# Low part of the probabilities made in place in two arrival buffers, their fetches issued by SP instead of ScalarE

## The chip, the cores and the metric

The kernel runs on one core of a Trainium2 chip. The metric is the device time of one execution in microseconds (us), the median over runs. In the profile, PE is TensorE's matrix products, PEld its weight loads, DVE VectorE, ACT ScalarE, POOL GpSimd, SP SyncE, which only issues transfers. A name with q (ACTq, SPq) is the engine's queue of instructions, where transfers are issued.

## What is computed

The reference adds two layers to x (4 batches, 512 tokens, 512 features), cut here to what matters:

```python
x = x + L0(x, cond)      # block sums, a small softmax, a projection, LayerNorm
# L1(x, cond): the layer norm of x is scaled and shifted by cond, then
qkv = (x1 @ qkv_w + qkv_b).reshape(Bc, Tc, 3, H, DH)      # H = 16 heads of DH = 128
attn = jnp.einsum('bthd,bshd->bhts', q, k) * scale
attn = jax.nn.softmax(attn, axis=-1)
attn_out = jnp.einsum('bhts,bshd->bthd', attn, v).reshape(Bc, Tc, INNER)
x = x + gate1 * (attn_out @ out_w + out_b)
h = jax.nn.gelu(x2 @ ffn_w1 + ffn_b1, approximate=False)
x = x + gate2 * (h @ ffn_w2 + ffn_b2)
```

## The kernel before

Each operand of a large product is kept as two parts, HI, the value rounded to fp32r, and LO, the rest. Three products (HI x HI, HI x LO, LO x HI) make one. `product` emits them; a tile of 128 x 512 with one contraction of 512 takes 12 matrix instructions.

The attention runs over 64 heads n = 0 to 63, in 4 groups g of weights by 4 batches b by 4 heads h. TensorE's order is written out in `pe_order`: for each head K, Q (24 instructions), D (12: probabilities of head n-4 by V, giving O), S (12: the scores of head n). Behind every fourth head, from n = 7 on, stand V of the next batch and the output product Y of the last (96 instructions). From 64 on come H and Z, the two products of the feed-forward part, which use other buffers or the same ones again.

A head's probabilities travel like this. VectorE takes the negative row maximum (`neg_max`), ScalarE the exponential into `prob`, GpSimd scales by 1/sum (`normalise`), VectorE transposes 32 x 32 blocks in place ("turn", semaphore `turned`). Then the head goes through HBM, so that whole blocks change places: `send_out(n)` on SP stores it to `p_mid` in four transfers of 256 KB (semaphore `p_stored`), and `bring_back(n)` on ScalarE fetches it in four of 256 KB into `rawT` (`p_loaded`). "cut" on ScalarE rounds quarter j to `probT[:, HI, j]` (`c_hi`), and `low_part` on GpSimd subtracts: `probT[:, LO, j] = rawT - HI` (`c_lo`), which D of TensorE waits for. K, Q, V, O and x pass from PSUM likewise: ScalarE copies HI (line 796, 794), VectorE makes LO (line 1000, 998).

Each engine goes through its own list in order. ScalarE's and VectorE's lists are the order of TensorE's tiles with extra items put behind named tiles (`ACT_EXTRA`, `DVE_EXTRA`). On ScalarE, a head n is: K, Q, O of n-4, cut of n-3, exponentials of n, bring_back of n-2. The last waits for the stores of n-2 and, quarter by quarter, for `c_lo` of n-3, since there is one rawT.

SP's list is a loop over n: `send_out(n - 1)`, then `others(n)`, with the transfers that a head needs besides:

```python
if n in (3, 8, 12):
    keep_x(n // HG + (n < HG))      # x to HBM, 1 MB
if n in (4, 8, 12):
    first_use(n // HG)              # xT to HBM (2 MB), wait for x in HBM, initial sum (1 MB)
...
    for quarter in ((0, 1), (2,), (3,))[h]:
        load_xT(xT_mid[0], nb, quarter)      # 512 KB each, for the batch after this
if n % SLOTS == 12 and g < G - 1:
    load_raw(qkv_v[MK][g + 1], 4 * (g + 1))  # 1 MB of weights of the next group
```

GpSimd's list for head n is: low part of n-3, normalise of n, then a piece of the next weights, which it splits into HI and LO (lines 632, 634; `W`). It splits the first piece of the K weights of the next group at the end of heads 13, 29 and 45.

The functions that the diff touches follow, with the lines of the profile.

## Time and profile before

| what | value |
|---|---|
| median of 3 runs | 1556.91 us |
| lowest and highest of them | 1555.99 and 1561.11 us |
| the profiled execution | 1553.57 us |
| its span, first to last instruction | 1551.8 us |
| mean granted TensorE clock of it | 0.987 of full speed |
| TensorE busy | 1478.9 us, 95% of the span |
| VectorE busy | 883.8 us, 57% |
| ScalarE busy | 572.4 us, 37% |
| GpSimd busy | 777.5 us, 50% |

Busy time counts instructions that work on data, not those that issue transfers or wait. Idle time of an engine is put down to what ended it. Times of single rows are from the profiled execution, which lies 3.3 us below the median.

### The profile page before, as it was taken

To read this page: it belongs to the slowest core of one execution; us is meant where nothing else is said; L and a number is where in the kernel's file an instruction comes from. 1 tells how busy PE (TensorE), PEld (TensorE's weight loads), DVE (VectorE), ACT (ScalarE), POOL (GpSimd) and SP (SyncE) were. 2 spreads that over 40 slices of the span, in tenths; PEclk is the share of its full clock that TensorE was granted. 3 is DMA by queue.
4 is the path that set the end of the run, shared out by engine and by line. 5 is a ranking of instruction groups with operands and counts; after the bars stand their busy time and mean duration, and the time that the engine had idled before them with its cause. 6 is when DMAs were issued, how large, how long until landed. Compare 5 with 4: busy or idle time off the path is not lost.

```text
span 1551.8 us, 17898 instructions
## 1 busy us (share of the span) xinstructions
PE 1478.9 (95%) x6414; PEld 1187.0 (76%) x6414; DVE 883.8 (57%) x1573; ACT 572.4 (37%) x1166; POOL 777.5 (50%) x803
## 2 busy tenths in 40 slices
PE   4798899999999999999999999999999899999998
PEld 2276677778788888888888887887877788888887
DVE  5668677664554645546464454667756744333355
ACT  1045435453453634436354353534633221111110
POOL 2845738277663738748364873845655504122000
PEclk9899999999999999999999999999999999999999
DMA  9346766685845757666485585859377466323343
GB/s 325 135 143 159 230 183 161 182 259 162 241 124 152 187 146 209 189 191 171 128 204 157 155 252 152 207 143 244 99 248 223 160 226 230 108 92 126 109 129 102
DMA packets 217992, 273.31 MB, mean 176 GB/s; under 512 B 12320, under 2 KB 143456, under 8 KB 214824
## 3 DMA queue, kind: packets, MB, share of 16 engines
q1 hardware_dynamic: 181040, 205.05, 47.7%
q10 hardware_dynamic: 36864, 67.13, 12.9%
q8 instruction: 51, 0.84, 0.2%
q14 instruction: 37, 0.30, 0.1%
HBM read 175.60 MB, written 96.53 MB: 175 GB/s over the span
## 4 chain that ended last, share of the span: by engine, by line
PE 71%; DVE 12%; POOL 5%; ACT 5%; DMA 4%; issue 2%; ACTq 1%; SPq 0%; DVEq 0%; POOLq 0%
PE ps_m L1162 52%; PE ps_s L1162 17%; DMA rawT<-p_mid 4%; POOL probT L701 3%; ACT prob L846 2%; DVE stats L936 2%; DVE prob L1051 1%; ACTq L804 1%; DVE acc L963 1%; DVE QK L1000 1%; DVE raw L884 1%; DVE raw L960 1%; ACT probT L855 1%; POOL W L634 1%; ACT QK L796 1%
## 5 line engine op out<-in xcount | busy, mean ns | idle before, releaser
L701 POOL TENSOR_TENSOR probT<-rawT,probT 128x512 fp32r<-128x512 f32 x256 | 327.9, 1310 | 311.5 <-ACT probT L855 309.7
L1162 PE MATMUL ps_m<-xT,W 128*128 128x512 f32 x1536 | 360.6, 390 | 0.6 <-DVE xT L998 0.6
L1162 PEld LDWEIGHTS ps_m<-xT,W 128*128 128x128 f32 x1536 | 288.8, 188 | 62.1 <-DVE xT L998 2.3
L696 POOL TENSOR_SCALAR prob<-prob,row_inv 128x512 f32<-128x512 f32 x256 | 176.2, 705 | 84.8 <-DVE row_inv L1046 83.7
L1162 PE MATMUL ps_s<-QK 128*128 128x512 f32 x768 | 192.6, 397 | 15.1 <-DVE QK L1000 14.9
L1000 DVE SCALAR_TENSOR_TENSOR QK<-ps_m,cols,QK 128x512 fp32r<-128x512 f32 x128 | 94.5, 739 | 191.6 <-ACT QK L796 191.4
L846 ACT ACTIVATE prob<-ps_s,neg_max 128x512 f32<-128x512 f32 x256 | 172.6, 688 | 56.5 <-DVE neg_max L1041 56.5
L796 ACT ACTIVATE QK<-ps_m,cols 128x512 fp32r<-128x512 f32 x128 | 85.5, 689 | 284.2 <-PE ps_m L1162 230.6
L1162 PE MATMUL ps_m<-probT,V 128*128 128x512 f32 x768 | 185.9, 390 | 1.4 <-POOL probT L701 1.4
L1162 PEld LDWEIGHTS ps_s<-QK 128*128 128x128 f32 x768 | 143.5, 190 | 54.2 <-DVE QK L1000 25.2
L1162 PE MATMUL ps_m<-W,O 128*128 128x512 f32 x768 | 179.6, 392 | 4.3 <-DVE V L998 4.3
L1162 PE MATMUL ps_m<-W,xT 128*128 128x512 f32 x768 | 177.4, 389 | 2.9 <-POOL W L634 2.9
L1162 PE MATMUL ps_s<-xT,W 128*128 128x512 f32 x768 | 176.7, 389 | 0.0
L1162 PEld LDWEIGHTS ps_m<-W,O 128*128 128x128 f32 x768 | 144.7, 189 | 35.7 <-DVE V L998 5.2
L1162 PEld LDWEIGHTS ps_m<-W,xT 128*128 128x128 f32 x768 | 143.9, 188 | 34.0 <-issue 4.1
L1162 PEld LDWEIGHTS ps_m<-probT,V 128*128 128x128 f32 x768 | 143.6, 188 | 32.9 <-POOL probT L701 3.1
L1051 DVE STREAM_TRANSPOSE prob<-prob 128x512 f32<-128x512 f32 x256 | 165.4, 684 | 4.7 <-POOL prob L696 4.6
L1162 PEld LDWEIGHTS ps_s<-xT,W 128*128 128x128 f32 x768 | 144.1, 188 | 29.9
L855 ACT CAST probT<-rawT 128x512 fp32r<-128x512 f32 x256 | 146.9, 619 | 46.9 <-DMA rawT<-p_mid 45.4
L1041 DVE TENSOR_REDUCE neg_max<-ps_s 128x1 f32<-128x512 f32 x256 | 162.7, 677 | 0.2
L864 ACT ACTIVATE prob<-ps_s,cols 128x512 f32<-128x512 f32 x64 | 44.0, 690 | 264.9 <-PE ps_s L1162 260.8
L632 POOL TENSOR_SCALAR W<-raw 128x512 fp32r<-128x512 f32 x96 | 65.6, 683 | 151.0 <-DMA raw<-in_L_cond_ffn_w 116.3
(135 smaller groups left out, 1329.7 us busy)
## 6 DMA issues: line engine op xcount, KB each, us to landing
p_mid<-prob SPq DMA_DIRECT2D x256, 256.0 KB, 4.8
rawT<-p_mid ACTq DMA_DIRECT2D x256, 256.0 KB, 5.4
xT<-xT_mid SPq DMA_DIRECT2D x96, 512.0 KB, 6.6
xT_mid<-xT SPq DMA_DIRECT2D x8, 2048.0 KB, 7.4
raw<-in_L_cond_qkv_w SPq DMA_DIRECT2D x12, 1024.0 KB, 6.0
raw<-in_L_cond_ffn_w SPq DMA_DIRECT2D x8, 1024.0 KB, 9.0
acc<-in_x SPq DMA_DIRECT2D x4, 1024.0 KB, 8.0
ada_raw<-in_L_cond_ada_w SPq DMA_DIRECT2D x4, 1024.0 KB, 10.5
```

The costliest lines, as they stand in the source:

```text
L632: nc.gpsimd.tensor_scalar(hi, src, 1.0, 1.0, ALU.mult, ALU.mult).then_inc(w_hi, 1)
L696: nc.gpsimd.tensor_scalar(prob_tile(n, t), prob_tile(n, t), row_inv[:, t:t + 1], 1.0, ALU.mult, ALU.mult).then_inc(norm_done, 1)
L701: nc.gpsimd.tensor_tensor(probT[:, LO, j, :], rawT[:, j, :], f(probT[:, HI, j, :]), ALU.subtract).then_inc(c_lo, 1)
L796: nc.scalar.activation(dst, bank, ACT.Identity, bias=bias).then_inc(hi_done, 1)
L846: nc.scalar.activation(prob_tile(n, t), by_block(ps_s[:, t, :]), ACT.Exp, bias=neg_max[:, t:t + 1], accum_out=row_sum[:, t:t + 1]).then_in ...
L855: nc.scalar.copy(probT[:, HI, j, :], rawT[:, j, :]).then_inc(c_hi, 1)
L864: nc.scalar.activation(x4[:, j, :], four[j], ACT.Gelu, bias=cols[:, 3 * H + 4 * (n // B) + j:3 * H + 4 * (n // B) + j + 1]) \
L936: link(v.bn_stats(stats[:, i, :], src))
L1000: v.scalar_tensor_tensor(out=dst, in0=bank, scalar=bias, in1=f(hi_part), op0=ALU.add, op1=ALU.subtract).then_inc(m_free, 1)
L1041: v.tensor_reduce(neg_max[:, t:t + 1], ps_s[:, t, :], axis=AX_X, op=ALU.max, negate=True).then_inc(max_done, 1)
L1051: v.transpose(prob_tile(n, t), prob_tile(n, t)).then_inc(turned, 1)
L1162: last = mm(out_ap, stationary(a, k), moving(c, k), start=(k == 0 and n == 0), stop=(k == last_k - 1 and n == len(PAIRS) - 1))
```

## The change

`probT` gets a third part: HI as before, and two arrival buffers 1 + n % 2 in place of LO and rawT. The fetch lands in the arrival buffer of its head; cut reads it there; `low_part` subtracts HI from it in place, and D reads it as the low part. rawT is gone, with the same sum of memory; where it served once more, for x of batch 3 on its way back, a part of `prob` serves.

`bring_back` stands on SP now, in the loop behind `send_out(n - 1)` and ahead of `others(n)`, for head n - 2. Its waits are `p_stored` of its head, `m_done` of O of the head two before it (the last reader of that arrival buffer) and, quarter by quarter, `c_hi` of the head before it.

```diff
--- before.py
+++ after.py
@@ -130,7 +130,6 @@
 
 ACT_EXTRA, DVE_EXTRA = {}, {}
 for _n in range(NH):
-    put(ACT_EXTRA, ("S", _n + 2, TT - 1) if _n + 2 < NH else ("H", 0, 2 * (_n - NH + 2) + 1), ("back", _n))
     put(ACT_EXTRA, ("Q", LAG - 1) if _n == 0 else ("O", _n - 1), *[("cut", _n, j) for j in range(TT)])
     _next = clump_tiles(_n)[1][:2] if clump(_n) else (("K", _n + 1), ("Q", _n + 1))
     put(DVE_EXTRA, ("S", _n, 2), ("inv", _n, 0))
@@ -226,18 +225,17 @@
         proj_rows = Wk_sb[0:B, 0, :]
         att_sb = Wk_sb[:, 1, 0:KT * B]
         V = sb("V", [P, 2, TT, 512], F32R)
-        probT = sb("probT", [P, 2, TT, S], F32R)
+        probT = sb("probT", [P, 3, TT, S], F32R)
         later = ExitStack()
         O = sb("O", [P, 2, HG, S], F32R, stack=later)
         later.close()
         xx_in = sb("xx_in", [P, 2, TT, D])
         QK = sb("QK", [P, 2, 2, S], F32R)
-        rawT = sb("rawT", [P, TT, S])
         hid0 = W[:, MK]
         cond_sb = proj[0:B, :]
 
         def hid(u):
-            return hid0 if u == 0 else (probT, V)[u % 2]
+            return hid0 if u == 0 else (probT[:, 0:2], V)[u % 2]
 
         ps_s = ctx.enter_context(nc.psum_tensor("ps_s", [P, 4, 512], F32))
         ps_m = ctx.enter_context(nc.psum_tensor("ps_m", [P, 4, 512], F32))
@@ -250,6 +248,10 @@
         def prob_tile(n, t):
 
             return prob[:, n % 2].rearrange("p (s i c) -> p s i c", s=S // SQ, i=TT)[:, :, t, :]
+
+        def arrival(n):
+
+            return 1 + n % 2
 
         def by_block(ap):
             return ap.rearrange("p (s c) -> p s c", c=SQ)
@@ -382,7 +384,7 @@
             return (x4 if b == 0 else raw)[:, i, :]
 
         def x_back_buf(b):
-            return raw if b < 3 else rawT
+            return raw if b < 3 else prob[:, (NH - 1) % 2].rearrange("p (i d) -> p i d", i=TT)
 
         block = ctx.enter_context(nc.Block())
 
@@ -426,6 +428,18 @@
                 for q in range(TT):
                     sp.dma_start(p_mid[n % SLOTS_D, :, :, q, :].rearrange("s k e -> k s e"),
                                  prob[SQ * q:SQ * q + SQ, n % 2].rearrange("p (s e) -> p s e", s=S // SQ)).then_inc(p_stored[n % 2], 16)
+
+            def bring_back(n):
+
+                sp.wait_ge(p_stored[n % 2], 16 * TT * (n // 2 + 1))
+                if n > 1:
+                    sp.wait_ge(m_done, AT[("O", n - 2)] + 1)
+                for j in range(TT):
+                    if n:
+                        sp.wait_ge(c_hi, TT * (n - 1) + j + 1)
+                    sp.dma_start(f(probT[:, arrival(n), j, :]),
+                                 p_mid[n % SLOTS_D, TT * j:TT * j + TT].rearrange("s k q e -> (s k) (q e)")) \
+                        .then_inc(p_loaded[j], 16)
 
             sp.dma_start(cond_sb, cond).then_inc(small_loaded, 16)
             sp.dma_start(bias_rows[0:48, :], qkv_b.rearrange("(r c) -> r c", c=P)).then_inc(small_loaded, 16)
@@ -529,16 +543,20 @@
 
             for n in range(1, NH):
                 send_out(n - 1)
+                if n > 1:
+                    bring_back(n - 2)
                 if n == NH - 5:
                     sp.wait_ge(xx_stored, 16)
                     load_x_back(1)
                 others(n)
             send_out(NH - 1)
+            bring_back(NH - 2)
+            bring_back(NH - 1)
             sp.wait_ge(res_done, TT * 2)
             load_gate(3, 2)
             sp.wait_ge(raw_free, R_MLP + 2)
             load_x_back(2)
-            sp.wait_ge(c_lo, TT * NH)
+            sp.wait_ge(p_stored[(NH - 1) % 2], 16 * TT * NH // 2)
             load_x_back(3)
             store_xT(1, 1)
             init_acc(1, ffn_b2)
@@ -698,8 +716,8 @@
 
             def low_part(n, j):
                 pool.wait_ge(c_hi, TT * n + j + 1)
-                nc.gpsimd.tensor_tensor(probT[:, LO, j, :], rawT[:, j, :], f(probT[:, HI, j, :]),
-                                        ALU.subtract).then_inc(c_lo, 1)
+                low = probT[:, arrival(n), j, :]
+                nc.gpsimd.tensor_tensor(low, f(low), f(probT[:, HI, j, :]), ALU.subtract).then_inc(c_lo, 1)
 
             def used(*tile):
                 pool.wait_ge(m_done, AT[tile] + 1)
@@ -795,15 +813,6 @@
                 else:
                     nc.scalar.activation(dst, bank, ACT.Identity, bias=bias).then_inc(hi_done, 1)
 
-            def bring_back(n):
-
-                act.wait_ge(p_stored[n % 2], 16 * TT * (n // 2 + 1))
-                for j in range(TT):
-                    if n:
-                        act.wait_ge(c_lo, TT * (n - 1) + j + 1)
-                    act.dma_start(rawT[:, j, :], p_mid[n % SLOTS_D, TT * j:TT * j + TT].rearrange("s k q e -> (s k) (q e)")) \
-                        .then_inc(p_loaded[j], 16)
-
             mods = [0]
 
             def modulate(stage, b, k, bank):
@@ -845,14 +854,12 @@
                         act.wait_ge(p_stored[n % 2], 16 * TT * (n // 2))
                     nc.scalar.activation(prob_tile(n, t), by_block(ps_s[:, t, :]), ACT.Exp, bias=neg_max[:, t:t + 1],
                                          accum_out=row_sum[:, t:t + 1]).then_inc(exp_done, 1)
-                elif kind == "back":
-                    bring_back(n)
                 elif kind == "cut":
                     j = tile[2]
                     act.wait_ge(p_loaded[j], 16 * (n + 1))
                     if n and j == 0:
                         act.wait_ge(m_done, AT[("O", n - 1)] + 1)
-                    nc.scalar.copy(probT[:, HI, j, :], rawT[:, j, :]).then_inc(c_hi, 1)
+                    nc.scalar.copy(probT[:, HI, j, :], f(probT[:, arrival(n), j, :])).then_inc(c_hi, 1)
                 elif kind == "H":
                     j = tile[2]
                     at = 4 * n + j
@@ -1244,7 +1251,7 @@
                         pe.wait_ge(m_free, AT[("V", g, b, j)] + 1)
                     pe.wait_ge(c_lo, TT * n + j + 1)
                     last = product(bank, lambda a, k: V[:, a, k, P * h:P * h + P],
-                                   lambda c, k: probT[:, c, k, :], j, j + 1, TT)
+                                   lambda c, k: probT[:, arrival(n) if c else HI, k, :], j, j + 1, TT)
                     if j == TT - 1:
                         last.then_inc(m_done, 1)
                 elif kind == "H":
```

SP's list at n = 12, before: the stores of head 11, then the transfers that `first_use` and the others issue, then the stores of head 12. Names are out<-in; brackets hold the semaphores waited for.

```order
L427 DMA p_mid<-prob 32x16x128 [waits turned]
L427 DMA p_mid<-prob 32x16x128 x3
L466 DMA x_mid<-acc 128x2048 [waits x_new]
L393 DMA xT_mid<-xT 128x4096 [waits m_free]
L404 DMA acc<-in_L_cond_out_b 128x4x512 [waits hat_done,x_stored]
L397 DMA xT<-xT_mid 128x1024 [waits m_done,xT_stored0]
L397 DMA xT<-xT_mid 128x1024
L401 DMA raw<-in_L_cond_qkv_w 128x4x512 [waits raw_free]
L427 DMA p_mid<-prob 32x16x128 [waits turned]
L427 DMA p_mid<-prob 32x16x128 x3
```

The same place after, to the stores of head 12:

```order
L429 DMA p_mid<-prob 32x16x128 [waits turned]
L429 DMA p_mid<-prob 32x16x128 x3
L440 DMA probT<-p_mid 128x512 [waits c_hi,m_done,p_stored0]
L440 DMA probT<-p_mid 128x512 [waits c_hi] x3
L480 DMA x_mid<-acc 128x2048 [waits x_new]
L395 DMA xT_mid<-xT 128x4096 [waits m_free]
L406 DMA acc<-in_L_cond_out_b 128x4x512 [waits hat_done,x_stored]
L399 DMA xT<-xT_mid 128x1024 [waits m_done,xT_stored0]
L399 DMA xT<-xT_mid 128x1024
L403 DMA raw<-in_L_cond_qkv_w 128x4x512 [waits raw_free]
L429 DMA p_mid<-prob 32x16x128 [waits turned]
L429 DMA p_mid<-prob 32x16x128 x3
```

The fetches of head 10 (line 440) stand between the stores of head 11 and everything else of this head; those of head 11 follow the last row shown.

ScalarE's list from the exponentials of head 4 (`prob,row_sum`) to the cuts of head 2, before:

```order
L846 ACTIVATE prob,row_sum<-ps_s,neg_max 128x16x32 [waits p_stored0,max_done]
L846 ACTIVATE prob,row_sum<-ps_s,neg_max 128x16x32 [waits max_done] x3
L804 DMA rawT<-p_mid 128x512 [waits c_lo,p_stored0]
L804 DMA rawT<-p_mid 128x512 [waits c_lo] x3
L796 ACTIVATE QK<-ps_m,cols 128x512 [waits m_done] x2
L796 ACTIVATE O<-ps_m,cols 128x512 [waits m_done]
L855 CAST probT<-rawT 128x512 [waits m_done,p_loaded0]
L855 CAST probT<-rawT 128x512 [waits p_loaded1]
L855 CAST probT<-rawT 128x512 [waits p_loaded2]
L855 CAST probT<-rawT 128x512 [waits p_loaded3]
```

And after:

```order
L855 ACTIVATE prob,row_sum<-ps_s,neg_max 128x16x32 [waits p_stored0,max_done]
L855 ACTIVATE prob,row_sum<-ps_s,neg_max 128x16x32 [waits max_done] x3
L814 ACTIVATE QK<-ps_m,cols 128x512 [waits m_done] x2
L814 ACTIVATE O<-ps_m,cols 128x512 [waits m_done]
L862 CAST probT<-probT 128x512 [waits m_done,p_loaded0]
L862 CAST probT<-probT 128x512 [waits p_loaded1]
L862 CAST probT<-probT 128x512 [waits p_loaded2]
L862 CAST probT<-probT 128x512 [waits p_loaded3]
```

The four fetches with their waits for `c_lo` and `p_stored` are gone from between the exponentials and the copies of K and Q; the cuts read `probT`. TensorE's and VectorE's lists keep their order.

## Rows read from the trace of the kernel before

**Rows 1.** Page: the span and the chain that ended last, by engine.

```profile
span 1551.8 us, 17898 instructions
...
PE 71%; DVE 12%; POOL 5%; ACT 5%; DMA 4%; issue 2%; ACTq 1%; SPq 0%; DVEq 0%; POOLq 0%
...
```

**Rows 2.** Windows: us, busy us of each engine (instructions), TensorE's granted clock, DMA share, GB/s.

```profile
...
84.00:1240.00 1156.00, 1118.19 (x4902) 913.50 (x4903) 697.52 (x1303) 517.98 (x1083) 684.20 (x702) 0.99 0.66 182
170.00:185.00 15.00, 11.97 (x39) 8.53 (x38) 11.21 (x19) 8.30 (x19) 12.55 (x13) 0.77 0.81 219
...
```

**Rows 3.** Waits: engine line waited for, us in total, times, longest us.

```profile
...
ACT QK L796 <- POOL probT L701: 32.0, 22, 2.0
...
ACT QK L796 <- issue: 21.5, 12, 3.7
...
PE ps_s L1162 <- DVE QK L1000: 14.9, 16, 2.5
...
PE ps_m L1162 <- POOL W L634: 2.9, 3, 1.0
...
PE ps_m L1162 <- POOL probT L701: 1.4, 4, 0.5
...
```

**Rows 4.** Chain, 112 to 215 us: start us, us, what.

```profile
...
152.40 5.01 POOL probT L701 x4
157.43 12.48 DMA rawT<-p_mid
...
173.93 0.70 ACT QK L796
...
```

**Rows 5.** Timeline of TensorE, 112 to 183 us: start, us, what, [idle before <- releaser].

```profile
...
116.67 0.73 PE L1162 MATMUL ps_s<-QK 128*128 128x512 f32 x2 [1.04 <-DVE QK L1000]
117.98 2.55 PE L1162 MATMUL ps_s<-QK 128*128 128x512 f32 x10 [0.58 <-DVE QK L1000]
...
175.46 5.95 PE L1162 MATMUL ps_s<-QK 128*128 128x512 f32 x12 [2.51 <-DVE QK L1000]
...
```

**Rows 6.** Groups of instructions: shape and count | busy us, mean ns | idle before.

```profile
...
L701 POOL TENSOR_TENSOR probT<-rawT,probT 128x512 fp32r<-128x512 f32 x256 | 327.9, 1310 | 311.5 <-ACT probT L855 309.7 <-POOL W L634 1.2
...
L667 POOL TENSOR_TENSOR acc<-acc,wide 128x512 f32<-128x512 f32 x16 | 20.4, 1291 | 1.6 <-DVE prob L953 1.6
...
```

**Rows 7.** Timeline of SP, 284 to 325 us.

```profile
...
290.70 1.36 SPq L466 DMA_DIRECT2D x_mid<-acc  x1
...
301.20 2.08 SPq L401 DMA_DIRECT2D raw<-in_L_cond_qkv_w  x1
314.78 3.63 SPq L427 DMA_DIRECT2D p_mid<-prob  x4
...
```

**Rows 8.** DMA issues, 290 to 315 us: count, KB each, median us to landing.

```profile
...
raw<-in_L_cond_qkv_w SPq DMA_DIRECT2D x1, 1024.0 KB, 17.4
...
```

**Rows 9.** Timeline of ScalarE, 296 to 350 us.

```profile
...
303.90 2.17 ACT L855 CAST probT<-rawT 128x512 fp32r<-128x512 f32 x4
...
325.94 2.56 ACT L855 CAST probT<-rawT 128x512 fp32r<-128x512 f32 x4 [0.18 <-DMA rawT<-p_mid]
...
```

**Rows 10.** ScalarE's fetch issues, line 804: ns of one issue min/median/max, and landing.

```profile
...
L804 ACTq DMA_DIRECT2D rawT<-p_mid x256: 326/444/1652, 127.8 to 1176.8; - x128
...
DMA to landing us min/median/max: 2.4/5.4/12.5
```

**Rows 11.** Chain, 600 to 740 us.

```profile
...
648.82 8.15 DMA rawT<-p_mid
...
```

**Rows 12.** Timeline of a plain head, 600 to 662 us.

```profile
...
644.73 3.38 SPq L427 DMA_DIRECT2D p_mid<-prob  x4
...
645.42 5.05 POOL L701 TENSOR_TENSOR probT<-rawT,probT 128x512 fp32r<-128x512 f32 x4 [1.12 <-ACT probT L855]
...
652.10 2.88 PE L1162 MATMUL ps_m<-probT,V 128*128 128x512 f32 x12
...
655.88 3.51 SPq L427 DMA_DIRECT2D p_mid<-prob  x4
...
```

## The prediction

> **What bounds the kernel now.** I read the page first: the chain that ended last lies on TensorE for 71% of the span, on VectorE for 12% [rows 1]. So a gain can only come from TensorE's idle time. The windows give where that is: from 84 to 1240 us, the attention, TensorE is busy 1118.2 of 1156.0 us, 38 us idle [rows 2]. The diff touches nothing ahead of or behind that stretch but one load.
>
> The waits say on whom TensorE waits there [rows 3]: 16 times, 14.9 us in all, a score product stands still for QK from VectorE; 2.9 us go to the weight split on GpSimd and 1.4 us to the low part of the probabilities. VectorE makes the low part of QK behind ScalarE's copy, and two further rows say on whom those copies wait: 32.0 us on the low part of GpSimd and 21.5 us on "issue". QK needs nothing of the low part. It is the four fetches ahead of it on ScalarE (`bring_back`) that wait for `c_lo`, since the one buffer rawT is free only then.
>
> The chain shows such a case in the prologue of the heads [rows 4]: low part for 5.01 us to 157.4, the fetch it releases takes 12.48 us, and K of head 6 is copied only at 173.93. TensorE's timeline has the price: the score products of head 6 begin after a gap of 2.51 us at 175.46, and the dozen takes 5.95 us [rows 5] where a dozen of that shape takes 2.88 elsewhere, as the probability products in [rows 12] do. The granted clock of this stretch is 0.77 on the mean [rows 2], thus part of it at 1.2 GHz instead of 2.4, right behind TensorE's gap.
>
> **The change part by part.**
>
> *In place.* 256 subtractions read and write one arrival tile instead of reading rawT and writing the low half. GpSimd's 256 take 1310 ns on the mean, and 16 additions of the same size which already write one of their inputs take 1291 ns [rows 6]. I take nothing; the bounds are 256 x 19 ns = 5 us less and, by the sign turned round, 5 us more, in both cases on GpSimd and spread over 64 heads. The casts on ScalarE keep their form. Cost 0.
>
> *Removed from ScalarE.* 64 groups of four issues with 64 x 4 semaphore waits. Their cost is the hold of the K copy behind them. What TensorE can get back: 14.9 us of QK waits, less the two of head 1, 1.04 + 0.58, which come before the first fetch [rows 5], is 13.3 us. The weight split's 2.9 us are of the same making: at 648.8 a fetch begins which takes 8.15 us, cast, low part, K copy and split shift behind it [rows 11], and the V products wait for the split; three times. The 1.4 us of low part waits follow from late fetches too. And 5.95 - 2.88 = 3.1 us of slow clock go with the gap at 175. Sum: 13.3 + 2.9 + 1.4 + 3.1 = **20.7 us**. VectorE's own work for the later batches stands next in line in heads 4 to 11 and could keep some of it, which is why this is nearer the top than the middle of what I believe possible; the lower bound is the half, 10 us.
>
> *Two arrival buffers.* The fetch of head n waits for the cast of n-1 and the last product of n-2 instead of the low part of n-1. In a plain head this is three to four microseconds earlier (the low part took 5.05 us from 645.42, [rows 12]), but it has no effect alone: SP issues it behind its own four stores, which take from 644.73 to 648.11, and ScalarE's began at about 648.5. So fetches start where they did.
>
> *Added to SP.* All issues now stand in one order. Two things come of it. First, SP's load: a plain head lasts 655.88 - 644.73 = 11.15 us; SP spends 3.38 on stores [rows 12], 4 x 0.44 on fetches by the median on ScalarE [rows 10], some 1.4 on a part of x if it is like the x store of [rows 7]. That is 6.5, hidden. With the longest fetch issue seen, 1.65 us, all four take 6.6 and the sum is 11.3: just full.
>
> Second, **what stands behind the new wait**. In heads 8, 12, 16 and so on, the stores of the head before go out in the middle of the 96 V and output products, but the new fetch behind them waits for a cast that comes after those products. All that SP does for this head is now held. Mostly that is a load with a head or more to spare. Head 12 has no spare: today x is stored at 290.70, then come xT, the initial sum, two parts of x and the K weights, the last issue at 301.20 taking 2.08 us; next the stores of head 12 at 314.78 [rows 7]. The cast that is waited for runs 303.90 to 306.07 [rows 9]. With 0.8 us for four fetches (they are handed out as the casts end) the x store moves to 306.9, by 16.2 us. The last issue ends at 319.5, the stores of head 12 are 4.7 us late, and in the same queue stand 6 MB ahead of them (1 of x, 2 of xT, then 1 each of sum, x parts and weights), whose last 1 MB today takes 17.4 us to land [rows 8]: it would land at 301.2 + 16.2 + 17.4 = 334.8, the fetch of head 11 about 2 us later, near 337. Its first cast today begins at 325.94 [rows 9], so it is 11 us late. TensorE has a reserve: in a plain head the low part ends at 650.5 and the last quarter of the product that uses it starts at 652.10 + 9 x 0.24 = 654.3 [rows 12], 3.8 us. What is left is 11 - 3.8 = 7.2 us, once; late next are that product, the exponentials that ScalarE has behind the cast, and the K copy. Bounds: 0, if the queue doesn't hold it; 12, if the reserve is already used up. I take **7**.
>
> ScalarE's fetches travelled beside this queue until now. The Trainium skill, page "DMA: Bandwidth & Descriptors", section "Queues, rings and completion order", states that each DMA engine goes round-robin between the queue rows that have work; by it a fetch in SP's own row loses its turn among 6 MB, which speaks against the change at this place. The same page, section "Issuing engines are not separate DMA queues", says that issuing from several engines saves only issue time; by that the loss would be near nothing and the sum 20.7.
>
> *Tail.* The x of batch 3 returns into prob instead of rawT, sooner, onto a landing with 20 us to spare. 0.
>
> Sum: 20.7 - 7 = 13.7 us less. The profiled execution took 1553.57 us (1551.8 and 1.8 around it), so 1539.9. The runs shown have a median of 1556.91, 3.3 above it; I forecast on that: **1543.2 us**.
>
> **The rivals.**
> - *Full gain, no queue loss*: fetches aren't held by what is in the same queue. For it: SP's stores and the transfers behind them overlap today as well. Against: a transfer of 1 MB in that very stretch took 17.4 us to land behind the others of its queue [rows 8]. 1556.9 - 20.7 = 1536.2. [...]
> - *Gain eaten*: VectorE's own work keeps half (10 us), and head 12 costs 12 us or small delays of the same kind arise in each of the 14 heads behind V and output products. 1556.9 - 10 + 10 = about 1556. The late batches of stage 0 speak for it, the QK waits late in the stretch against.
> - *SP becomes the bound, slower*: its place is the plain head, of which there are 49. It decides from the point at which fetches land more than 3.8 us later than their cast wants them, that is if each fetch issue takes 1.65 us behind the stores. At 4.5 us late, 0.7 x 49 = 34 us are lost against 20.7 gained: 1556.9 + 13.6 = 1570.5. For it: an issue right behind four stores took 1.36 us at 290.70 [rows 7]. Against: 6.5 of 11.15 us by the medians.
>
> **Chances.** Main case 0.48, full gain 0.21, gain eaten 0.16, SP the bound 0.15. No change is within 0.3%, 4.7 us, which is about what a measurement of this kernel can tell. The first two are faster: 0.69; same 0.16; slower 0.15. Range 1533 to 1560: it takes in the full gain with 3 us for the in-place bound, the main case with its bounds (1539 to 1554), and the eaten gain; what is left out is most of the last rival.
>
> **What the profile after would show.** Right: ScalarE's waits for the low part ahead of QK, 32.0 us, are gone, and TensorE's QK waits fall from 14.9 to about 2; no gap of 2.5 us near 170 and no slow clock there; the subtraction stays at 1.3 us; near 320 to 340 a new gap of some 7 us, with casts waiting for the fetch and SP's x store at about 300. Wrong: QK waits stay with VectorE's own work ahead of them; the fetches' time to landing, 5.4 us now [rows 10], rises by more than 4 in plain heads; SP stands without a pause. If TensorE waits for the low part in plain heads, the slower case is there.

## The result, and the profile after

The changed kernel took 1544.8 us (median of 4 runs, 1542.08 to 1547.37) against 1556.45 us (4 runs, 1555.35 to 1561.11) of the kernel before on the same chip: a ratio of 0.9919, interval 0.9893 to 0.9946, **11.7 us faster**. Taken once more later it stood at 1539.84 us, ratio 0.9901 (0.9886 to 0.9916). I had forecast 1543.2 us and faster.

The page of the profiled execution (1544.77 us), the lines that answer to [rows 1]:

```profile
span 1543.0 us, 17898 instructions
...
PE 73%; DVE 11%; DMA 4%; SPq 4%; POOL 3%; ACT 3%; issue 1%; DVEq 0%; POOLq 0%; ACTq 0%
```

SP's issues, 0% of the chain before, are 4% of it now. The windows, columns as in [rows 2]:

```profile
84.00:1240.00 1156.00, 1125.01 (x4940) 923.83 (x4939) 711.83 (x1312) 515.01 (x1085) 679.02 (x701) 0.99 0.65 183
170.00:185.00 15.00, 13.56 (x55) 9.40 (x54) 10.23 (x20) 9.27 (x19) 10.44 (x11) 1.00 0.83 252
```

From 170 to 185 us TensorE is granted 1.00 instead of 0.77 of its clock. The waits, columns as in [rows 3]:

```profile
ACT probT L862 <- DMA probT<-p_mid: 25.1, 10, 10.0
...
PE ps_m L1169 <- POOL probT L720: 6.2, 6, 4.7
...
PE ps_m L1169 <- DVE V L1005: 5.5, 2, 3.5
...
PE ps_s L1169 <- DVE QK L1007: 4.0, 6, 1.0
```

ScalarE's waits ahead of the QK copies for the low part (32.0 us) and for "issue" (21.5) are gone, as is the wait for the weight split. TensorE's waits for QK fell from 14.9 to 4.0 us. The longest wait for the low part rose from 0.5 to 4.7 us: one place, shown below.

The prologue of the heads on TensorE's timeline, against [rows 5]:

```profile
167.59 2.88 PE L1169 MATMUL ps_s<-QK 128*128 128x512 f32 x12
```

The dozen score products that began at 175.46 behind a gap of 2.51 us and took 5.95 us begins at 167.59 with no gap and takes 2.88.

**Where along the program the time goes.** I took the start of each head's first score product from TensorE's timelines of both kernels; nine heads stand here. Minus is ahead of the kernel before, in us:

```
head            6      8     12     14     15     16     20     59     63
changed      -7.9   -8.5   -9.7  -10.2   -2.4   -1.8   -3.3   -8.8   -9.2
```

The lead grows to 10.2 us at head 14, 8.4 of it are lost by head 16, and 7.4 come back by the end. The gains sum to 10.2 + 7.4 = 17.6 us.

**Head 12** is where it is lost. SP's timeline, changed kernel, against [rows 7]:

```profile
296.79 0.43 SPq L480 DMA_DIRECT2D x_mid<-acc  x1
...
305.97 0.48 SPq L403 DMA_DIRECT2D raw<-in_L_cond_qkv_w  x1
306.50 13.72 SPq L429 DMA_DIRECT2D p_mid<-prob  x4
320.33 4.89 SPq L440 DMA_DIRECT2D probT<-p_mid  x4
```

Four stores, 3.63 us in [rows 7], now need 13.72 us to be issued, with 6 MB issued ahead of them within the 10 us from 296.79 on; the fetch of head 11 comes only behind them. ScalarE's timeline, its cast of head 11:

```profile
326.11 0.62 ACT L862 CAST probT<-probT 128x512 fp32r<-128x512 f32 x1 [10.03 <-DMA probT<-p_mid]
```

And TensorE's:

```profile
317.92 5.60 PE L1169 MATMUL ps_m<-xT,W 128*128 128x512 f32 x24
328.22 5.95 PE L1169 MATMUL ps_m<-probT,V 128*128 128x512 f32 x12 [4.70 <-POOL probT L720]
334.82 0.74 PE L1169 MATMUL ps_s<-QK 128*128 128x512 f32 x2 [0.65 <-DVE QK L1007]
336.13 2.56 PE L1169 MATMUL ps_s<-QK 128*128 128x512 f32 x10 [0.57 <-DVE QK L1007]
```

The clock over that dozen, columns as in [rows 2]:

```profile
328.20:333.20 5.00, 4.86 (x11) 3.20 (x12) 1.00 (x4) 4.08 (x11) 4.58 (x5) 0.50 0.99 301
```

A gap of 4.70 us, a dozen that takes 5.95 us instead of 2.88, with half the clock granted (0.50), and two small waits behind it: 4.70 + 3.07 + 1.22 = 9.0 us, of which 8.4 appear as lost lead.

The subtraction in place (the group that answers to the first row of [rows 6]) and a plain head on SP (against [rows 12]):

```profile
L720 POOL TENSOR_TENSOR probT<-probT 128x512 fp32r<-128x512 f32 x256 | 324.9, 1303 | 331.5 <-ACT probT L862 331.0
```

```profile
641.24 3.37 SPq L429 DMA_DIRECT2D p_mid<-prob  x4
644.72 3.48 SPq L440 DMA_DIRECT2D probT<-p_mid  x4
648.24 0.43 SPq L399 DMA_DIRECT2D xT<-xT_mid  x1
```

### The profile page after: what moved, and what is told of

Same layout as the page of the kernel before. It is cut to its first block, busy times and chain, and to the rows that moved or that the text cites. A ratio compares the mean times of both kernels' runs of the same rounds, so it can differ in the third digit from the quotient of the medians.

```text
span 1543.0 us, 17898 instructions
## 1 busy us (share of the span) xinstructions
PE 1476.5 (96%) x6414; PEld 1190.0 (77%) x6414; DVE 893.5 (58%) x1573; ACT 568.1 (37%) x1166; POOL 772.5 (50%) x803
## 4 chain that ended last, share of the span: by engine, by line
PE 73%; DVE 11%; DMA 4%; SPq 4%; POOL 3%; ACT 3%; issue 1%; DVEq 0%; POOLq 0%; ACTq 0%
PE ps_m L1169 53%; PE ps_s L1169 18%; SPq L429 2%; ACT prob L855 2%; DVE stats L943 2%; DMA raw<-in_L_cond_ffn_w 1%; SPq L440 1%; DVE prob L1058 1%; DVE raw L891 1%; DMA probT<-p_mid 1%; DVE acc L970 1%; DMA raw<-x_mid 1%; DVE QK L1007 1%; DVE raw L967 1%; POOL W L652 1%
## 5 line engine op out<-in xcount | busy, mean ns | idle before, releaser
L720 POOL TENSOR_TENSOR probT<-probT 128x512 fp32r<-128x512 f32 x256 | 324.9, 1303 | 331.5 <-ACT probT L862 331.0
L1169 PE MATMUL ps_m<-probT,V 128*128 128x512 f32 x768 | 189.5, 395 | 6.8 <-POOL probT L720 6.2
L1169 PE MATMUL ps_s<-QK 128*128 128x512 f32 x768 | 187.6, 392 | 4.0 <-DVE QK L1007 4.0
L862 ACT CAST probT<-probT 128x512 fp32r<-128x512 f32 x256 | 141.3, 622 | 25.5 <-DMA probT<-p_mid 25.1
## 6 DMA issues: line engine op xcount, KB each, us to landing
ada_raw<-in_L_cond_ada_w SPq DMA_DIRECT2D x4, 1024.0 KB, 11.2
```

What stands on the lines that cost most here:

```text
L720: nc.gpsimd.tensor_tensor(low, f(low), f(probT[:, HI, j, :]), ALU.subtract).then_inc(c_lo, 1)
L862: nc.scalar.copy(probT[:, HI, j, :], f(probT[:, arrival(n), j, :])).then_inc(c_hi, 1)
L1169: last = mm(out_ap, stationary(a, k), moving(c, k), start=(k == 0 and n == 0), stop=(k == last_k - 1 and n == len(PAIRS) - 1))
```

## The experiments

My theory was that of the prediction: ScalarE's copies were held because its fetches waited for the low part, the one arrival buffer being free only then; and head 12 costs what it does because the fetch stands behind the bulk. The rivals: ScalarE's own time for issuing holds them, whatever it waits for; and the bulk slows every fetch, wherever it stands. Leads below are against the kernel before at the same head, as in the table above. Edits are shown against the changed kernel unless the text says otherwise, and "..." stands for lines left out. Where an expectation speaks of e3, it means the first of these runs.

**Two arrival buffers, ScalarE issues.** The change without the move to SP:

```diff
+    put(ACT_EXTRA, ("S", _n + 2, TT - 1) if _n + 2 < NH else ("H", 0, 2 * (_n - NH + 2) + 1), ("back", _n))
...
-                if n > 1:
-                    bring_back(n - 2)
...
+            def bring_back(n):
+
+                act.wait_ge(p_stored[n % 2], 16 * TT * (n // 2 + 1))
+                if n > 1:
+                    act.wait_ge(m_done, AT[("O", n - 2)] + 1)
+                for j in range(TT):
+                    if n:
+                        act.wait_ge(c_hi, TT * (n - 1) + j + 1)
...
```

> Half of the change alone: two arrival buffers and the low part in place, but ScalarE issues the fetches, where it did in the kernel before. The waits are those of the changed kernel (stores, last product two heads before, cast of the head before), which are all over when ScalarE gets there. Theory A: what held the K copy was the wait for the low part. Then ScalarE's waits for the low part ahead of QK (32.0 us before) fall to 0, TensorE's QK waits from 14.9 to 4 to 6 us, and nothing is lost at head 12, since SP's list is that of the kernel before: 1536 to 1541 us. Theory B: the issues themselves hold ScalarE, 4 x 0.44 us and up to 4 x 1.65 where the queue is full. Then idle time before the K copy put down to issue stays at 20 us or more, TensorE's QK waits stay above 8 us, and the time is 1547 to 1553 us.

1555.69 us, ratio 1.0003 (0.9992 to 1.0015): no gain at all, and slower than either theory allowed. The lead is 1.4 us at head 5 and below 1 us at every other head. Its waits:

```profile
ACT probT L861 <- DMA probT<-p_mid: 48.4, 41, 5.0
ACT QK L799 <- issue: 47.0, 28, 3.7
...
PE ps_s L1168 <- DVE QK L1006: 12.6, 16, 2.6
```

The wait for the low part is gone from the rows, but the hold isn't: before, 32.0 + 21.5 = 53.5 us; here 47.0 us, all "issue". The plain head on ScalarE shows it:

```profile
648.39 0.33 ACTq L809 DMA_DIRECT2D probT<-p_mid  x1
...
648.76 1.19 ACTq L809 DMA_DIRECT2D probT<-p_mid  x1
...
649.99 1.15 ACTq L809 DMA_DIRECT2D probT<-p_mid  x2
```

Nothing is waited for, and yet four issues fill 648.39 to 651.14, and the QK copy comes behind them, at 651.18. My theory of the low part fell here.

**Twice as many issues** (edit against the kernel before: each quarter is fetched by two transfers of half the size, with no new wait):

```diff
-                    act.dma_start(rawT[:, j, :], p_mid[n % SLOTS_D, TT * j:TT * j + TT].rearrange("s k q e -> (s k) (q e)")) \
-                        .then_inc(p_loaded[j], 16)
+                    for part in range(2):
+                        at = TT * j + 2 * part
+                        act.dma_start(rawT[64 * part:64 * part + 64, j, :],
+                                      p_mid[n % SLOTS_D, at:at + 2].rearrange("s k q e -> (s k) (q e)")) \
+                            .then_inc(p_loaded[j], 16)
...
-                    act.wait_ge(p_loaded[j], 16 * (n + 1))
+                    act.wait_ge(p_loaded[j], 32 * (n + 1))
```

> The kernel before, with each quarter of a fetch issued as two transfers of 64 partitions, so ScalarE issues eight instead of four per head; bytes, waits and buffers are the same. Theory A (the time of ScalarE's issues in front of the K copy is what the change took away): with 4 x 0.44 us and more added, the idle time before the QK copies grows by 40 us or more over the 53.5 of before (32.0 low part, 21.5 issue), TensorE's QK waits rise well over 14.9, and the time by 10 to 40 us, 1566 to 1597 us. Theory B (the wait for data, low part or transfer, is the cost): within 3 us of the kernel before, 1553 to 1559 us.

1685.98 us, ratio 1.0842 (1.0826 to 1.0859): 131 us slower, far above what I had thought possible. The waits and a plain head on ScalarE:

```profile
ACT QK L796 <- issue: 131.5, 27, 11.4
PE ps_s L1165 <- DVE QK L1003: 96.1, 74, 8.0
```

```profile
653.52 0.45 ACTq L806 DMA_DIRECT2D rawT<-p_mid  x1
...
654.00 1.59 ACTq L806 DMA_DIRECT2D rawT<-p_mid  x1
...
655.63 4.04 ACTq L806 DMA_DIRECT2D rawT<-p_mid  x6
659.72 1.26 ACT L796 ACTIVATE QK<-ps_m,cols 128x512 fp32r<-128x512 f32 x2 [5.33 <-PE ps_m L1165]
```

Eight issues take 6.1 us where four took 2.7, for the same bytes: more than twice, as each takes longer too (617 ns at the median against 444 in [rows 10]). Data didn't come later: a fetch lands after 4.2 us at the median (5.4 before), and TensorE waits 1.4 us for the low part, as before. So the hold goes by the time of the issues on ScalarE, and this and the run before settle the cause. Of the 131 us, 81 are TensorE's waits for QK (96.1 against 14.9); most of the rest is 51 us more busy time of TensorE (1530.3 against 1478.9) at a mean granted clock of 0.964 instead of 0.987. (The row puts the 5.33 us before the copy down to TensorE, but the copy starts 0.05 us behind the end of the last issue.)

**ScalarE issues at another place**, right behind the casts of the head before, with two buffers:

```diff
-    put(ACT_EXTRA, ("Q", LAG - 1) if _n == 0 else ("O", _n - 1), *[("cut", _n, j) for j in range(TT)])
+    if _n == 0:
+        put(ACT_EXTRA, ("S", 2, TT - 1), ("back", 0))
+    put(ACT_EXTRA, ("Q", LAG - 1) if _n == 0 else ("O", _n - 1), *[("cut", _n, j) for j in range(TT)],
+        *([("back", _n + 1)] if _n + 1 < NH else []))
...
```

> The kernel of e3 (two arrival buffers, ScalarE issues), with the four fetches moved in ScalarE's list from behind the exponentials, where the K and Q copies stood behind them, to the place right behind the casts, where the exponentials stand behind them and ScalarE mostly has time before these. Fetches then start some 3 us earlier as well. e3 had shown that with no wait for the low part left, ScalarE still stood 47.0 us in front of the K copies for the issue. Theory A (what costs is the time of the issues in front of the K copy, wherever else on ScalarE they may be): the idle time put down to issue before QK falls under 5 us, TensorE's QK waits to 3 to 5 us; with no loss at head 12 the lead is 10 us at head 8 and 12 to 18 us at the end, 1535 to 1543 us. Theory B (a list that also works on data is no place to issue from: the hold moves to the exponentials and from there to the row sums and the next copy): 1548 to 1556 us.

1544.8 us, ratio 0.9936 (0.9921 to 0.995), between what the two theories said and about half of what a version without any hold reaches below.

```profile
ACT prob L854 <- issue: 68.3, 24, 3.4
...
PE ps_s L1170 <- DVE QK L1008: 9.2, 12, 2.2
```

The hold has moved from the QK copies (1.2 us of "issue" left there) to the exponentials and become longer (68.3 us), but it costs TensorE less there. Not nothing: although SP's list is that of the kernel before, 4.7 us of lead are lost between heads 13 and 15. ScalarE's issues in front of those exponentials:

```profile
310.52 4.20 ACTq L811 DMA_DIRECT2D probT<-p_mid  x4
```

The exponentials start behind them, at 314.83, the QK copies behind those, and TensorE stands still for 2.18 us ahead of its score products at 319.03. With one buffer the fetches would have to wait for the low part at this place; that wasn't tried.

**One arrival buffer, SP issues**, the low part into a tile of its own again, the fetch waiting for `c_lo` and no longer for O:

```diff
-            return 1 + n % 2
+            return 2
...
-                        sp.wait_ge(c_hi, TT * (n - 1) + j + 1)
+                        sp.wait_ge(c_lo, TT * (n - 1) + j + 1)
...
```

> The other half alone: SP issues the fetches, at the place of the changed kernel, but into one arrival buffer, with the low part written to its own buffer; each quarter of the fetch waits for the low part of the head before, as in the kernel before. Theory A (the second buffer matters, as the fetch can start a low part earlier): fetches start about 2 to 3 us later in plain heads than in the changed kernel, casts wait for them in most heads (over 60 us in all against 25), and TensorE waits for the low part in some of them; the loss at head 12 stays: 1547 to 1556 us. Theory B (only the place on ScalarE mattered): the casts' waits rise, but within TensorE's reserve of 3.8 us, and the time is that of the changed kernel, 1543 to 1547 us.

1548.73 us, ratio 0.9957 (0.994 to 0.9973). The lead is 8.3 us at head 6 and 7.1 at head 14, near that of the changed kernel; then it falls to 4.9 us *behind* the kernel before at head 16. SP, ScalarE and TensorE there:

```profile
314.52 11.18 SPq L429 DMA_DIRECT2D p_mid<-prob  x4
```

```profile
331.48 1.28 ACT L860 CAST probT<-probT 128x512 fp32r<-128x512 f32 x2 [12.27 <-DMA probT<-p_mid]
```

```profile
333.58 3.96 PE L1167 MATMUL ps_m<-probT,V 128*128 128x512 f32 x9 [6.94 <-POOL probT L717]
```

So moving the issues gives the gain up to head 12, with the wait for the low part still there. The second buffer makes head 12 cost 8 us instead of 12. By the ratios it is worth 6 to 9 us (0.9957 against 0.9919 and 0.9901); what of that lies beyond the 4 us of head 12 is not explained. The mean subtraction out of place took 1296 ns here, in place 1303: in place costs nothing.

**The order on SP in every fourth head**: `others(n)` ahead of `bring_back(n - 2)` in heads 4, 8, 12 and so on.

```diff
-                if n > 1:
+                if n > 1 and n % HG:
                     bring_back(n - 2)
...
                 others(n)
+                if n > 1 and n % HG == 0:
+                    bring_back(n - 2)
```

> The changed kernel, with one edit in SP's list: in heads 4, 8, 12, ... 60 the other transfers of the head are issued ahead of the fetch (bring_back) instead of behind it. Theory: the gap of 4.7 us with its slow clock at head 14 comes from the place of the fetch, whose wait for the cast holds SP for some 17 us in these heads. Then the x store of head 12 starts at about 281 us instead of 296.8, the stores of head 12 at about 306 no longer take 12 us and more to land, and the lead over the kernel before stays at about 10 us through heads 14 and 15 instead of falling to 2. The fetch of head 10 now stands behind the 6 MB itself and may be up to 6 us late, of which TensorE's reserve of 3.8 us covers most; so 6 to 8 us better than the changed kernel, 1537 to 1539 us. Rival: it is not the place but the one queue for all that costs; then a gap of the same size opens one head earlier, for the fetch of head 10, and the time stays at 1543 to 1547.

1539.27 us, ratio 0.9895 (0.9877 to 0.9913). The loss of heads 14 to 16 is gone (lead 6.4 us at head 14, 7.8 at 16), but head 6 is only 0.7 us ahead instead of 7.9: the same loss now lies at head 4, where the store of xT and the initial sum went ahead of the fetch of head 2. The time can't be told from that of the changed kernel's repeat (0.9901). The loss moved with the bulk, as SP and ScalarE show:

```profile
151.82 4.98 SPq L440 DMA_DIRECT2D probT<-p_mid  x4
156.98 10.38 SPq L429 DMA_DIRECT2D p_mid<-prob  x4
```

```profile
167.43 2.55 ACT L864 CAST probT<-probT 128x512 fp32r<-128x512 f32 x4 [10.86 <-DMA probT<-p_mid]
```

**x and xT early**: in heads 8 and 12 the store of x, the store of xT and the initial sum go ahead of the fetch; the parts of xT and the K weights stay behind it. The added lines stand in SP's loop, behind `send_out(n - 1)`.

```diff
-                if n in (3, 8, 12):
-                    keep_x(n // HG + (n < HG))
+                if n == 3:
+                    keep_x(1)
...
-                if n in (4, 8, 12):
-                    first_use(n // HG)
+                if n == 4:
+                    first_use(1)
...
+                if n in (8, 12):
+                    keep_x(n // HG)
+                    first_use(n // HG)
```

> The changed kernel, with one edit in SP's list: in heads 8 and 12 the store of x, the store of xT and the initial sum go ahead of the fetch, the parts of x and the K weights stay behind it. Theory (the place of the fetch): at head 12 4 MB are then moved in the middle of the V and output products, where the queue is empty, and 2 MB remain behind the fetch; no cast waits over 3 us for head 11's fetch, no gap at head 14, no slow clock there. The lead over the kernel before is 10 us at heads 12 to 15; 8 us better than the changed kernel, 1536 to 1538 us. Rival (one queue costs wherever the bulk stands): fetch or stores of head 10 to 12 are late all the same and TensorE stands 3 us or more between heads 11 and 15, 1541 us or more.

1534.65 us, ratio 0.9859 (0.984 to 0.9878): the best version, 1.4% or some 21 us faster than before. SP and TensorE at the place of the old gap, and the waits:

```profile
314.78 3.40 SPq L429 DMA_DIRECT2D p_mid<-prob  x4
318.30 3.44 SPq L440 DMA_DIRECT2D probT<-p_mid  x4
```

```profile
322.16 2.88 PE L1172 MATMUL ps_m<-probT,V 128*128 128x512 f32 x12
324.88 2.88 PE L1172 MATMUL ps_s<-QK 128*128 128x512 f32 x12
```

```profile
ACT probT L865 <- DMA probT<-p_mid: 8.5, 2, 5.2
```

The stores are issued in 3.40 us again, TensorE has no gap, and the lead grows through this place (11.4 us at head 14, 12.7 at 16, 19.7 at 59).

**The fetch of head 11 alone by ScalarE**, behind the exponentials of head 13, in a queue of its own:

```diff
+put(ACT_EXTRA, ("S", 13, TT - 1), ("back", 11))
...
-                if n > 1:
+                if n > 1 and n - 2 != 11:
                     bring_back(n - 2)
...
```

> The changed kernel with one fetch, that of head 11, issued by ScalarE behind the exponentials of head 13, as in the kernel before; SP's list is otherwise the same, with 6 MB and the stores of head 12 late. Theory A (the fetch was late since it stands behind the late stores of head 12 and 6 MB in SP's order): it starts at about 310 instead of 320.3 us, the first cast of head 11 waits at most 4 us instead of 10.0, TensorE's gap of 4.7 us at head 14 with its slow clock is gone, and the lead stays near 9 to 10 us into head 15; the late stores of head 12 may cost 0 to 2 us a head later; 1536 to 1540 us. Theory B (the DMA engines are full with the 6 MB, in whichever queue a fetch stands): the cast waits 7 us or more and the loss of 7 us stays, 1543 to 1546 us.

1539.8 us, ratio 0.9896 (0.9877 to 0.9914), which can't be told from the changed kernel's repeat (0.9901). Heads 14 to 16 still lose 6.3 us. By that number the queue makes no difference; the timelines say otherwise. ScalarE, then GpSimd:

```profile
319.96 0.62 ACT L877 CAST probT<-probT 128x512 fp32r<-128x512 f32 x1 [3.74 <-DMA probT<-p_mid]
```

```profile
325.19 0.62 POOL L651 TENSOR_SCALAR W<-raw 128x512 fp32r<-128x512 f32 x1 [9.49 <-DMA raw<-in_L_cond_qkv_w]
...
327.11 4.98 POOL L721 TENSOR_TENSOR probT<-probT 128x512 fp32r<-128x512 f32 x4
```

The four quarters, issued from 309.0 to 313.3 us, landed by 320 to 324.3, ahead of K weights that SP had issued at 307.27 and that came at 325.19: the fetch did pass part of the bulk. But GpSimd splits those weights ahead of the low part of head 11 in its list. I tested this with the two runs below.

**The K weights ahead of the bulk**, with the fetch in SP's queue, and with the fetch by ScalarE (this edit together with the one above):

```diff
+                if n == 12:
+                    load_raw(qkv_v[MK][1], 4)
                 if n in (3, 8, 12):
                     keep_x(n // HG + (n < HG))
...
-                if n % SLOTS == 12 and g < G - 1:
+                if n % SLOTS == 12 and n > 12 and g < G - 1:
```

> The changed kernel, but in head 12 SP issues the K weights of the next round (1 MB) ahead of the store of x, xT and the initial sum, instead of behind the parts of xT; the fetch of head 11 stays in SP's queue. Theory A (what delays the fetch of head 11 is that it stands in SP's list behind the whole bulk, in order): the bulk ahead of it is the same 5 to 6 MB, so the first cast of head 11 still waits 8 to 10 us, TensorE still stands 4 to 5 us in front of the probability products near 328 us, and heads 14 to 16 still lose 7 to 9 us: the time is that of the changed kernel within 2 us. Theory B (what holds heads 13 to 15 is the weights, which GpSimd splits ahead of the low part of head 11): the weights land near 305 to 310 us instead of 322, and most of the loss, 5 us or more, goes: 1535 us.

1544.21 us, ratio 0.9924 (0.9895 to 0.9953), as the changed kernel. The weights are split at 312.79 us, and still:

```profile
326.31 1.95 ACT L864 CAST probT<-probT 128x512 fp32r<-128x512 f32 x3 [10.94 <-DMA probT<-p_mid]
```

In the changed kernel it is the place of the fetch in SP's list, not the weights; theory A held.

> The kernel in which ScalarE issues the fetch of head 11, with the K weights issued ahead of the store of x as well. In the kernel without that second edit, the fetch landed by 320 to 324 us although 5 MB stood in SP's queue, but GpSimd began the low part of head 11 only at 327.11, since it waited until 325.19 for the weights (landing 17.8 us after their issue). Theory A (a queue of its own lets the fetch pass the bulk, and the weights were all that was left): both are early here, the low part begins at 320 to 322 us, TensorE's stall at 328 us falls from 4.3 to below 1 us, the loss of heads 14 to 16 from 5.7 to 0 to 2 us, 4 us better than that kernel: about 1536 us. Theory B (with 5 MB on the way no fetch comes in time, in whatever queue, and the stores of head 12, which took 13 us to issue, hold the rest): the loss stays at 5 us or more, 1540 us.

1540.93 us, ratio 0.9902 (0.9885 to 0.9919). Of theory A the first half came true: the low part begins at 316.35 us (GpSimd's row), and the stall of 4.3 us is gone. The time isn't: between heads 14 and 16 it loses 7.3 us, as theory B had it. ScalarE and TensorE say with what:

```profile
324.05 0.69 ACT L870 ACTIVATE prob<-ps_s,neg_max 128x512 f32<-128x512 f32 x1 [2.78 <-DMA p_mid<-prob]
```

```profile
328.25 5.28 PE L1186 MATMUL ps_s<-QK 128*128 128x512 f32 x12 [4.23 <-DVE QK L1024]
```

The exponentials now wait for the stores of head 12, which free `prob` and had needed 13.02 us to be issued behind the bulk; the QK copies stand behind the exponentials, and the score products behind those. A single wait was taken away twice, and each time the next one, released by the same crowded queue, took most of the time back. Only the version with x and xT early, in which the stores of this place are issued in 3.4 us, gains at heads 14 to 16 and has no loss of that size elsewhere.

**The changed kernel again**, to see how far two takes of one kernel lie apart:

> The changed kernel once more, beside the three above on the same chip: 1542 to 1547 us, 0.5 to 1.0% under the kernel before, if nothing of the chip or the day matters; a rival would be a difference by chip, of a few tenths of a per cent.

1539.84 us, ratio 0.9901 (0.9886 to 0.9916). That is below the 1542 to 1547 us expected, and no run tells whether by the chip or by chance. Its lead is 13.6 us at head 14, 4.7 at 16 and 12.8 at 63: the same shape, 3 to 4 us further ahead. The runs with identical code up to head 11 scatter alike (5.2 to 10.2 us of lead at head 8). So 4 us in a single profile say nothing; what separates the kernels above is where leads are lost, and the ratios.

## Why the prediction was right, and where it was not

**What bounds, and the sign**: right. The gain came out of TensorE's waits in the attention, where I had put it: of the 8.8 us by which the profiled span fell, 6.4 are idle time of TensorE, and 2.4 are busy time (1478.9 to 1476.5 us), in which the slow dozen at 175 went and that at 328 came.

**In place costs nothing**: right, 1303 ns in place against 1296 ns out of place and 1310 before.

**The term of 20.7 us**: 17.6 us in the changed kernel. Of its parts, the QK waits gave back 12.1 of the 13.3 us (of the 4.0 us left, 1.6 belong to head 1, as reckoned, and 1.2 to the loss of head 12); the weight split gave its 2.9; the slow dozen at 175 its 3.1; the 1.4 us of low part waits stayed (6.2 less the 4.7 of head 12); the waits for V, which VectorE makes, rose from 4.3 to 5.5. That is 12.1 + 2.9 + 3.1 - 1.2 = 16.9; the last 0.7 us I can't assign. With x and xT early the median falls by some 21 us: the size of "full gain" could be reached, by another order of SP's list.

**The cause of the hold**: this step failed. I wrote: "It is the four fetches ahead of it on ScalarE (`bring_back`) that wait for `c_lo`". The run with two buffers on ScalarE removes that wait and gains nothing. What held the copies was the issuing: 2.7 us for four issues right behind SP's four stores. A row of the kernel before that I had not weighed, ScalarE's in the plain head, shows it:

```profile
650.08 1.14 ACTq L804 DMA_DIRECT2D rawT<-p_mid  x2
```

The low part ends at 645.42 + 5.05 = 650.47 [rows 12], the pair of issues runs from 650.08 to 651.22, and the QK copy starts at 651.26. The wait and the issue time lie on top of each other, and the view put the idle time down to only one of them. The size survived because it was read from TensorE's rows and the move to SP removes both the wait and the issues. That is luck as far as the cause goes: for two buffers alone, the same cause forecast a gain, and none came. The doubled issues show how steep this is: +131 us.

The Trainium skill, page "DMA: Bandwidth & Descriptors", section "Issuing engines are not separate DMA queues", says that issuing from several engines only saves the sequencer's time, usually small beside the transfer. The trace agrees on both: one fetch issue takes 0.44 us at the median and its landing 5.4 [rows 10]. What counted here is not that comparison but what stands behind the issues on ScalarE: taking them away from there gained 0.8 to 1.0% of the kernel.

**Two buffers have no effect alone**: right with ScalarE issuing (1.0003). I did not see that beside the move they are worth 4 us, at head 12.

**SP is not the bound**: right, but less loose than reckoned. Four fetch issues take 3.48 us on SP, not 4 x 0.44 = 1.8, since they come right behind the stores; a plain head costs SP 7.3 of 10.9 us, not 6.5 of 11.2.

**Head 12, 7 us**: 8.4, at the place and by the chain foretold. In the schedule of before (the lead of 9.7 us added), the x store went at 306.5 (I said 306.9) and the first cast was 9.9 us late (I said 11). Two parts were off. The stall is 4.7 us and not 7.2, as there was more reserve than 3.8; but behind a stall of that length the next dozen ran at the lower clock, as it had at 175, and I had counted that term only where it went away, not where it would come. And I had the delay in the landing of bytes, while most of it was SP's issue of the stores, 13.7 us in place of 3.6.

With the round-robin between queue rows, which I cited from the Trainium skill, page "DMA: Bandwidth & Descriptors", section "Queues, rings and completion order", the trace of the fetch of head 11 by ScalarE agrees: its quarters, issued 2 to 5 us behind the weights, landed 5 to 1 us ahead of them. But the stall only passed on to weights and then to the stores, and the time was the same. As a rival I had taken it for all or nothing.

**The rivals.** Full gain came in the version with x and xT early, not here. The eaten gain is nearest to the kernel with one buffer on SP (2.9 us of lead at head 63). SP as the bound, slower: no. The fetches of the changed kernel land sooner than before, 4.3 us in the median against 5.4 [rows 10]:

```profile
DMA to landing us min/median/max: 2.5/4.3/8.1
```

**The tail, 0**: right within 0.4 us (9.2 us of lead at head 63, 8.8 of the span).

**The time**: 1543.2 forecast, 1544.8 and 1539.8 measured. In the first take's profile the span fell by 8.8 us instead of 13.7; a gain 3.1 us too large, a loss 1.4 too small and the tail's 0.4 account for these 4.9. The median fell further, by 11.7, as the profile of before lay 3.3 us below its median; that the forecast stands so near the first median is in part luck. The bounds of the main case, which I gave as 1539 to 1554, don't follow from my terms: no loss at head 12 gives 1536.2, a gain of 10 with a loss of 12 gives 1558.9. The stated range holds both.

## What to carry to other kernels

A DMA issue is an instruction on its engine and costs that engine time; here the number of issues counted, not their bytes (one of 2 MB took 0.43 us at 297.27 in the changed kernel, one of 256 KB 0.44 at the median). Keep issues off an engine whose next item feeds the critical path, and test it by doubling their number. When all issues share one list, look for each transfer with a deadline that stands behind megabytes without one, and try moving the bulk rather than the urgent transfer: here the crowded queue held the next wait too. Where two waits end together, a profile names one; only a run without it tells which one costs.

## What the runs showed of the hardware

- The duration of an issue differed by what had been issued just before: 0.33 to 0.45 us for the first, 1.2 to 1.6 for the second behind four fresh stores, also where ScalarE issued it and SP the stores; four stores took 3.4 us in a plain head and up to 13.7 us behind 6 MB. The issuing engine's next instruction came only behind them.
- Halving the size of each transfer and doubling their number left the bytes equal, and the issues of the plain head shown took 6.1 us in place of 2.7.
- Twice (at 175 us before, at 328 us after) the dozen products behind a gap of 2.51 and 4.70 us ran in 5.95 us in place of 2.88, at a granted clock of 0.50, thus at 1.2 GHz and not 2.4. At that place in the experiments, a dozen behind a gap of 4 to 7 us took 4.6 to 5.3 us. Such a stall costs more than its length, here by 1.7 to 3.1 us, but not every stall does: in the changed kernel a gap of 3.55 us was followed by products at full clock. No run here tells the two kinds apart.

```profile
271.03 5.29 PE L1169 MATMUL ps_m<-W,O 128*128 128x512 f32 x22 [3.55 <-DVE V L1005]
```

```profile
271.00:274.00 3.00, 2.97 (x13) 2.47 (x14) 1.98 (x5) 0.00 (x0) 1.91 (x3) 1.00 0.00 0
```
